# Moving the sum into the experts' output from VectorE to GpSimd

**Profile.** The page is one execution under the profiler, slowest core; times in us unless marked ns, Lnnn a source line. Parts: engine busy times, 40 slices in busy tenths (PEclk is TensorE's granted clock), DMA queues, the critical chain, the costliest instruction groups (busy, mean ns, idle before and its releaser), DMA issues.

```text
span 317.5 us, 6177 instructions
## 1 busy us (share of the span) xinstructions
PE 288.4 (91%) x1940; PEld 231.1 (73%) x1940; DVE 245.8 (77%) x585; ACT 210.7 (66%) x549; POOL 132.2 (42%) x199
## 2 busy tenths in 40 slices
PE   7777899999999999999999987899899989999970
PEld 6675787778877878777877764778677768888850
DVE  3899678777477867478674568787878999999987
ACT  3535686877477876678784577457679668788920
POOL 2563657442424534235332847430156345235011
PEclk9977999999999999999999999979999999999996
DMA  7900210000000000000000020202032313411211
GB/s 225 378 34 1 86 49 0 3 2 0 2 0 0 0 0 0 0 0 0 0 0 2 0 66 2 68 1 68 0 79 92 102 51 113 132 33 38 68 28 66
DMA packets 7762, 14.21 MB, mean 45 GB/s; under 512 B 944, under 2 KB 1968, under 8 KB 7744
## 3 DMA queue, kind: packets, MB, share of 16 engines
q1 hardware_dynamic: 7456, 13.67, 13.1%
q10 hardware_dynamic: 288, 0.32, 0.3%
HBM read 13.43 MB, written 0.56 MB: 44 GB/s over the span
## 4 chain that ended last, share of the span: by engine, by line
PE 54%; DVE 24%; issue 9%; ACT 8%; POOL 2%; DMA 1%; SPq 1%; DVEq 1%; ACTq 0%; POOLq 0%
PE Rb L598 19%; PE Ob L651 9%; PE Tb L638 8%; DVE QK L937 8%; PE S L626 7%; PE S L598 4%; ACT V L568 3%; DVE tmp L1229 3%; PE Tb L864 2%; ACT Pr L454 2%; DVE QK L1219 2%; DVE wk_s L937 1%; DVE NVB L1053 1%; PE Ob L598 1%; POOL Pr L307 1%
## 5 line engine op out<-in xcount | busy, mean ns | idle before, releaser
L307 POOL TENSOR_SCALAR Pr<-Pr,rden 128x256 f32<-128x256 f32 x128 | 59.2, 482 | 92.5 <-DVE rden L1029 92.5
L454 ACT ACTIVATE Pr<-S,nm 128x256 f32<-128x256 f32 x128 | 58.8, 479 | 0.0
L568 ACT ACTIVATE V<-S,cols_sb 128x512 f32<-128x512 f32 x64 | 43.2, 676 | 18.0 <-DVE QK L937 9.2
L937 DVE TENSOR_TENSOR QK<-V,QK 128x512 fp32r<-128x512 f32 x64 | 49.0, 800 | 7.2 <-ACT QK L574 6.8
L598 PE MATMUL S<-xn2T,wk_s 128*128 128x512 f32 x192 | 48.7, 403 | 0.3 <-ACT V L568 0.3
L864 PE MATMUL Tb<-QK,wk_s 128*128 128x512 f32 x180 | 44.4, 393 | 3.2 <-DVE QK L937 3.2
L598 PEld LDWEIGHTS S<-xn2T,wk_s 128*128 128x128 f32 x192 | 36.7, 194 | 9.0 <-ACT V L568 1.2
L864 PEld LDWEIGHTS Tb<-QK,wk_s 128*128 128x128 f32 x180 | 33.3, 188 | 12.0 <-DVE QK L937 2.9
L1017 DVE TENSOR_REDUCE mx<-S 128x4 f32<-128x1024 f32 x32 | 39.1, 1222 | 2.2 <-PE S L626 0.8
L574 ACT ACTIVATE QK<-V 128x512 fp32r<-128x512 f32 x56 | 35.4, 633 | 2.8
L638 PE MATMUL Tb<-ident,Pr 128*128 128x128 f32 x256 | 33.6, 274 | 3.4 <-POOL Pr L307 3.4
(11 more groups left out here) (167 smaller groups left out, 454.0 us busy)
## 6 DMA issues: line engine op xcount, KB each, us to landing
Wraw<-in_w_t SPq DMA_DIRECT2D x16, 256.0 KB, 3.6
Pr<-cw_scratch SPq DMA_DIRECT2D x16, 256.0 KB, 3.2
Wraw<-in_wv SPq DMA_DIRECT2D x2, 512.0 KB, 8.6
PT<-in_wk SPq DMA_DIRECT2D x1, 768.0 KB, 6.7
acc<-in_wout SPq DMA_DIRECT2D x1, 512.0 KB, 10.0
V<-in_wq SPq DMA_DIRECT2D x1, 384.0 KB, 5.0
x_sb<-in_x SPq DMA_DIRECT2D x1, 384.0 KB, 7.1
yT<-in_ctx_t SPq DMA_DIRECT2D x1, 384.0 KB, 8.1
```

What stands on the lines that cost most here:

```text
L307: last = pool.tensor_scalar(Pr[:, p % 2, h, q, :], Pr[:, p % 2, h, q, :], rden[:, p % 4, h * QT + q:h * QT + q + 1], 1.0, ALU.mult, ALU.mult)
L454: last = act.activation(Pr[:, p % 2, h, q, :], S[:, p % 2, h, q * M:(q + 1) * M], ACT.Exp, bias=nm[:, p % 4, i:i + 1], scale=SCALE, accum_ ...
L568: act.activation(Hf[:, f, :], Hb[f], ACT.Gelu, bias=b1_sb[:, bass.ds(2 * FC * k + place(k, i)[0] * FC + f, 1)]).then_inc(gelu_done, 1)
L937: return dve.tensor_tensor(dst, full, hi.bitcast(F32), ALU.subtract)
```

**Timings so far.**

- time, median of 3 runs: 319.72 us (319.24 to 320.8)
- span of the profiled execution: 317.5 us
- TensorE matmul busy: 288.4 us (91%)
- VectorE busy: 245.8 us (77%)
- ScalarE busy: 210.7 us (66%)
- GpSimd busy: 132.2 us (42%)
- chain that ended last: PE 54%, DVE 24%, issue 9%, ACT 8%, POOL 2%

**Reference program.**

```python
logits = flat @ router_w.T + router_b
topk_vals, topk_idx = jax.lax.top_k(logits, 2)
topk_w = jax.nn.softmax(topk_vals, axis=-1)
for e in range(8):
    cw = jnp.sum(jnp.where(topk_idx == e, topk_w, 0.0), axis=-1)
    y = jax.nn.gelu(flat @ w1[e].T + b1[e], approximate=False)   # 128 -> 512
    y = y @ w2[e].T + b2[e]                                      # 512 -> 128
    out = out + y * cw[:, None]
out = out.reshape(b, s, h) + hidden_states
return _layernorm(out, ln_w, ln_b)
```

**Modification.** GpSimd adds `tmp` to `acc` for 15 of the 16 units, in a new `add_up` that stands ahead of and between the two halves of each expert's weight split, and three times behind the last split. `tmp` has two buffers, one for even and one for odd units. A gated eviction waits for the add of two units earlier to have read its buffer, TensorE's `down` and the gate rows wait for the eviction (`y_part`) instead of the add (`y_done`). The two halves of the last unit are still added by VectorE, after GpSimd's fifteenth add.

```diff
@@ -94,7 +79,7 @@
         Ws = wk_s
         acc = sb("acc", [P, TOK])
         wout_raw = acc[:, :].rearrange("p (c n) -> p c n", c=PAIRS)
-        tmp = sb("tmp", [P, CH])
+        tmp = sb("tmp", [P, 2, CH])
         ident = sb("ident", [P, P])
         rows_b = sb("rows_b", [P, ROWS])
         l1w, l1b, l2w, l2b = (rows_b[:, i * DIM:(i + 1) * DIM] for i in range(4))
@@ -238,7 +223,7 @@
 
                 e, c = place(k, i)
                 if not (first_pair(k) and i < 2):
-                    sp.wait_ge(y_done, 4 * k + i + 1)
+                    sp.wait_ge(y_part, 4 * k + i + 1)
                 gate(2 * k + e, c, i % 2)
 
             for e in range(2, 4):
@@ -388,10 +373,23 @@
             tail_power(2, 0)
             tail_power(2, 1)
             gap(1)
+            def add_up(k, i):
+
+                c = place(k, i)[1]
+                pool.wait_ge(y_part, 4 * k + i + 3)
+                if first_pair(k):
+                    pool.wait_ge(acc_ok, c + 1)
+                pool.wait_ge(y_done, 4 * k + i + 2)
+                part = acc[:, c * CH:(c + 1) * CH]
+                pool.tensor_tensor(part, part, tmp[:, i % 2, :], ALU.add).then_inc(y_done, 1)
+
             for e in range(2, 4):
                 pool.wait_ge(w2_done, e + 2)
                 pool.wait_ge(wraw_ok[e % 2], 64)
-                split(e, e % 2)
+                add_up(0, 2 * (e - 2))
+                split(e, e % 2, (0,))
+                add_up(0, 2 * (e - 2) + 1)
+                split(e, e % 2, (1,))
 
             pool.wait_ge(x1_ok, len(GROUPS))
             pool.wait_ge(xn2_ok, len(GROUPS))
@@ -401,7 +399,12 @@
                     pool.wait_ge(w2_done, 4 * k + 2 * s - 1)
                     pool.wait_ge(wraw_ok[s], 32 * (k + 1))
                     pool.sem_inc(pool_past, 1)
-                    split(2 * k + s, s)
+                    add_up(k - 1, 2 * s)
+                    split(2 * k + s, s, (0,))
+                    add_up(k - 1, 2 * s + 1)
+                    split(2 * k + s, s, (1,))
+            for i in range(3):
+                add_up(E // 2 - 1, i)
             for n, (ts, _) in enumerate(ENDS):
                 power(ts, NORMS + 2 * len(GROUPS) + n + 1)
 
@@ -857,7 +860,7 @@
                 s = e % 2
                 if c == 0:
                     pe.wait_ge(wsplit, 4 * (2 * k + e) + 4)
-                pe.wait_ge(y_done, 4 * k + i + 1)
+                pe.wait_ge(y_part, 4 * k + i + 1)
                 for f in range(FC):
                     pe.wait_ge(h_lo, 16 * k + 4 * i + f + 1)
                     for n, (x_, y_) in enumerate(SPLIT):
@@ -901,7 +904,7 @@
                 s = (E - 1) % 2
                 if n == 0:
                     pe.wait_ge(wsplit, 4 * E)
-                pe.wait_ge(y_done, 2 * E + n)
+                pe.wait_ge(y_part, 2 * E + n)
                 steps = [(f, x_, y_) for f in range(FC) for x_, y_ in SPLIT]
                 for i, (f, x_, y_) in enumerate(steps):
                     if n == 0 and i % len(SPLIT) == 0:
@@ -931,6 +934,7 @@
                 dve.wait_ge(dve_link, links[0])
 
             dve.sem_inc(o_lo, 1)
+            dve.sem_inc(y_part, 2)
             dve.sem_inc(y_done, 2)
 
             def lo_part(dst, full, hi):
@@ -1225,14 +1229,9 @@
                 e, c = place(k, i)
                 dve.wait_ge(cwB_ok[i % 2], 32 * k + 16 * (i // 2 + 1))
                 dve.wait_ge(w2_done, 4 * k + i + 2)
-                dve.wait_ge(y_done, 4 * k + i + 2)
-                dve.scalar_tensor_tensor(tmp[:], Yb[i % 2], b2_sb[:, bass.ds(2 * k + e, 1)], cwB[:, i % 2, :],
+                dve.wait_ge(y_done, 4 * k + i + 1)
+                dve.scalar_tensor_tensor(tmp[:, i % 2, :], Yb[i % 2], b2_sb[:, bass.ds(2 * k + e, 1)], cwB[:, i % 2, :],
                                          ALU.add, ALU.mult).then_inc(y_part, 1)
-                if first_pair(k):
-                    dve.wait_ge(acc_ok, c + 1)
-                dve.wait_ge(y_part, 4 * k + i + 1)
-                part = acc[:, c * CH:(c + 1) * CH]
-                dve.tensor_tensor(part, part, tmp[:], ALU.add).then_inc(y_done, 1)
 
 
             output_statistics(1)
@@ -1276,11 +1275,11 @@
                 dve.wait_ge(w2_done, 2 * E + 1 + n)
                 dve.wait_ge(y_done, 2 * E + 1 + n)
                 dve.wait_ge(cwB_ok[1], 16 * E)
-                dve.scalar_tensor_tensor(tmp[:, cols], Yb[1 - n][:, 0:CH // 2], b2_sb[:, E - 1:E], cwB[:, 1, cols],
+                dve.scalar_tensor_tensor(tmp[:, 1, cols], Yb[1 - n][:, 0:CH // 2], b2_sb[:, E - 1:E], cwB[:, 1, cols],
                                          ALU.add, ALU.mult).then_inc(y_part, 1)
-                dve.wait_ge(y_part, 2 * E + n)
+                dve.wait_ge(y_part, 2 * E + 2 + n)
                 part = acc[:, CH + n * CH // 2:CH + (n + 1) * CH // 2]
-                dve.tensor_tensor(part, part, tmp[:, cols], ALU.add).then_inc(y_done, 1)
+                dve.tensor_tensor(part, part, tmp[:, 1, cols], ALU.add).then_inc(y_done, 1)
 
 
             def sums(n):
```

**Estimate beforehand.** The prediction took TensorE as nearly full (units of at least 5.44 us) and VectorE as just as full in the experts' stage. It summed 319.7 + 0.7 - 0.7 + 0.8 = 320.5 us, range 317.3 to 323.3.

**After the run.** Slower: a run takes 1.2% more time than it did.

| | kernel before | changed kernel |
|---|---|---|
| time, median | 319.48 us (319.2 to 320.8, 4 runs) | 323.87 us (322.24 to 325.68, 4 runs) |
| ratio, 95% interval | 1 | 1.0119 [1.0070, 1.0168] |
| span of the profiled execution | 317.5 us | 320.8 us |
| VectorE busy | 245.8 us | 251.0 us |
| GpSimd busy | 132.2 us | 157.9 us |

The change makes the kernel 1.2% slower, some 3.8 us by the ratio; the two medians lie 4.4 us apart, within the ratio's interval. VectorE does fifteen adds less and is busy 5.2 us longer.

What follows compares the result with a forecast made beforehand.

Steps and rivals of the forecast that it cites:

- GpSimd and VectorE hold each other up: Experts' stage: a low part takes 0.69 us alone and 1.64 us beside GpSimd's split, so VectorE doesn't get 13.8 us back.
- 0.65 to 0.75 us of delay on VectorE for an add on GpSimd: Steady stretch: a 1.46 us GpSimd add delays VectorE about half its length, against 0.69 us taken away; VectorE even or 1 us worse.
- +0.7 us for the steady stretch: 232 to 300 us: GpSimd's bursts after each pair of units grow by two adds, so TensorE's 1.42 us stall stays or grows.
- -0.7 us at the start: VectorE's add at 224.41 us, which delays low parts TensorE awaits for 1.43 us at 227.78, goes away.
- +0.8 us at the end: Before TensorE's last transposes: the fifteenth add takes 1.4 us on GpSimd and a further handover, instead of VectorE's 0.69 us.
- The wait for the eviction instead of the add: TensorE's `down` and gate rows: the forecast's sum holds no term for this changed wait.
- The other side, 317.3 us if the adds had cost VectorE nothing: GpSimd's adds fall beside evictions or idle VectorE, TensorE loses 2 us of waits; faster by over 0.5% had chance 0.27.

**Why the prediction was right on the direction and the mechanism, and wrong on the size of its main term.**

The main cause: a low part, VectorE's subtraction of two inputs in SBUF, and an instruction of GpSimd on SBUF don't run at the same time, so each add moved to GpSimd took more time from VectorE than it gave back. VectorE's low parts went from 837 to 1202 ns, VectorE set the pace of the steady stretch, and a unit grew from 5.44 to 6.08 us. With the adds on GpSimd left out and all else kept the kernel took 315.73 us, 0.9847 of the kernel before, against 1.0119 with them; with all adds in place but, from the fifth unit on, the low parts' first input in PSUM it took 316.89 us, 0.9904, and the low parts 691 ns.

The forecast was 320.5 us from 319.7, with 317.3 to 323.3 as the range. The measured ratio makes 323.3 us of the 319.48 us of before, the range's edge, and the changed kernel's own median, 323.87 us, lies 0.6 us over it. So the change cost 3.8 us where 0.8 us was forecast, and that it is still inside the range is luck. The direction, too, was held loosely: slower by over 0.5% had a chance of 0.35, less than the 0.38 for a time within 0.5%. Point by point:

- **GpSimd and VectorE hold each other up: right.** Kept on VectorE and with fifteen like them done on GpSimd besides, whose results nobody waits for, the adds made the kernel 1.0470 times as long (335.30 us). It is the exclusion and not a dependence on the moved add that costs. That a low part is stopped by its second input in SBUF the forecast didn't say; it had only seen that the evictions, which read PSUM, didn't stretch.
- **0.65 to 0.75 us of delay on VectorE for an add on GpSimd: the step that failed.** By the means from 232 to 300 us, with the undisturbed 690 ns of a low part and 420 ns of a cast taken off, the changed kernel's 46 low parts lost 46 x 0.512 = 23.6 us and its 8 casts 8 x 0.755 = 6.0 us, 29.6 us in all. Before, low parts, adds and casts lost 7.1 + 4.8 + 2.4 = 14.3 us. The 12 adds in that stretch thus added 15.3 us, an estimate of 1.28 us each, near to what an add of GpSimd lasts when undisturbed (1.26 to 1.30 us), against 0.69 us saved. In one place of the timeline it is 1.10 us: three low parts with an add among them take 2.99 us, three undisturbed ones 1.89 us. Against the kernel without GpSimd's adds, whose 51 low parts lost 9.1 us and 8 casts 3.7 us by means of 868 and 884 ns, it is 16.8 us, 1.40 us each; what lies over 1.10 us may be delay by the splits, which the adds shift; no run shows it apart. The forecast divided the old loss by GpSimd's busy time, which gave 0.43 us per microsecond. That busy time was stretched by the same waits (the subtraction is 1351 ns where the low parts read PSUM, 1464 before), and part of it had met evictions that it doesn't disturb. The added work fell nearly all on low parts: the add starts when the eviction has ended, or a little later, when `down` or GpSimd's own work ahead of it ends, and what VectorE does next is low parts. So an add took an estimated 1.1 to 1.4 us from VectorE, close to its full undisturbed duration and not half of it.
- **+0.7 us for the steady stretch: too small by 3.1 us, by the failed step.** From the start of `down` of the fourth unit to the first half of the last one it took 65.50 us before (237.40 to 302.90) and 69.32 us after (235.64 to 304.96), +3.8 us.
- **-0.7 us at the start: right, -0.8 us.** VectorE's first add is gone from the time before the third `down`. From the first to the fourth `down` it took 20.88 us before (216.52 to 237.40) and 20.07 us after (215.57 to 235.64). TensorE's wait at the third `down` fell from 1.43 to 0.51 us; in three other kernels without that add on VectorE it was 0.63 us, and with the adds kept on VectorE under the change's waits 1.41 us.
- **+0.8 us at the end: right, 0.6 us, and as much again from the exclusion.** From the last full eviction to the transposes it took 2.13 us, and 1.52 us with that add alone put back on VectorE (323.97 us, a gain that the times don't resolve). From `down` of the last unit to the transposes the change adds 1.20 us (4.06 us, from 304.96 to 309.02, against 2.86, from 302.90 to 305.76); the other 0.6 us is the four low parts beside the add ahead of it, 3.58 us. With the low parts reading PSUM it is gone: 3.47 us from `down` to the transposes (298.86 to 302.33).
- **The wait for the eviction instead of the add: rightly given no term.** Alone, with all adds on VectorE, it made 0.9997 [0.9969, 1.0025].
- **The other side, 317.3 us if the adds had cost VectorE nothing: well aimed, too cautious.** Without them it was 0.9847, 4.9 us less. A kernel whose VectorE and TensorE are both nearly full gained 2.4 us of waits in the steady stretch (63.09 us against 65.50), 0.8 us at the start and 0.7 us at the end; the rest of the 4.9 us is within the interval.

The terms as measured, -0.8 + 3.8 + 1.2, make +4.2 us; the ratio makes +3.8 us, with an interval from 2.2 to 5.4 us. The Trainium skill, page "Perfetto Trace Analysis", section "Optimizing Scalar/DVE Operations", warns that moving work from VectorE to GpSimd may not help since they share an SBUF read port; this trace agrees, with 251.0 us of VectorE busy time for fifteen adds less, where it had 245.8 us.

**What to carry to other kernels.**

Before an elementwise instruction goes from VectorE to GpSimd, look at what VectorE runs beside it: if that has two SBUF inputs, and VectorE is nearly full, charge VectorE the whole undisturbed duration on GpSimd (here some 1.3 us for 0.69 us saved). The subtraction with one input in PSUM and the gated eviction, which reads PSUM and SBUF, needed no charge here (691 and 742 ns beside GpSimd). One input in SBUF alone was no safety: the casts went from 714 to 1175 ns. A mean of stretched instructions divided by GpSimd's busy time hides this price, since the busy time holds waits of its own and overlaps with work that it doesn't disturb; single instructions in the timeline show it. With the adds on GpSimd, changing where VectorE's operand lies made 0.9904 of 1.0119. That run read a bank with other contents; a correct kernel would have to keep the gelu's output in PSUM, and whether it can was not tried.

**What the runs showed of the hardware that was not expected.**

The exclusion is sharp and mutual. In the changed kernel 27 low parts with two SBUF inputs, from 210 us on, began inside an instruction of GpSimd's splits or adds and outlasted it; each ended 0.54 to 0.55 us after it, and they lasted up to 2.23 us. One, at 242.26 us, began 0.02 us after a subtraction of GpSimd and took its usual 0.67 us; that subtraction took 1.84 us, so there GpSimd was the one that waited. The same shape with one input in PSUM took 691 ns wherever it fell. GpSimd's adds took from 1.26 us undisturbed to 1.74 us in the changed kernel, and to 1.80 us in the kernel with fifteen idle adds on GpSimd besides.

TensorE's granted clock differed between executions with nearly the same work ahead of it. The kernel before had TensorE idle for 0.90 us between 200 and 204 us, and was then at half clock (1.2 GHz) from 210 to 212 us; the changed kernel had the same 0.90 us of idle time and kept the full clock (2.4 GHz):

```profile
200.00:204.00 4.00, 3.10 (x25) 2.12 (x24) 2.39 (x11) 2.90 (x5) 1.42 (x2) 1.00 0.43 131
...
210.00:212.00 2.00, 2.00 (x6) 1.52 (x6) 1.79 (x12) 1.92 (x3) 0.70 (x1) 0.50 0.00 0
```

The first number behind each stretch is its length, then come TensorE's busy time, its weight loads, VectorE, ScalarE, GpSimd, and in the third column from the right the granted clock. For the changed kernel the same stretches are:

```profile
200.00:204.00 4.00, 3.10 (x25) 2.28 (x25) 2.67 (x10) 2.89 (x5) 1.30 (x2) 1.00 0.40 131
...
210.00:212.00 2.00, 1.95 (x12) 1.30 (x11) 1.83 (x11) 1.97 (x4) 0.70 (x1) 1.00 0.00 0
```

Twelve matmuls took 4.60 us there before (from 208.54 us) and 3.00 us after (from 208.13 us). What it cost in all is less, since TensorE then waited for VectorE in the faster execution: from these matmuls to the first `down` it was 7.98 us before and 7.44 us after. So 0.5 us of the difference between the kernels is hidden in the two profiled spans, which differ by 3.3 us (317.5 and 320.8 us).
